# Recurrent layer of a four-layer graph network: who narrows h's upper half to f16, VectorE or ScalarE

## The diff under test

The cast of h to the upper half moves from DVE to ACT for all slots but the first two. ACT does it for the slot after its own count, between 1 - z and tanh; DVE, at the place where it had the cast, waits for it and computes the lower half as before. ACT gains a wait for h (`h_ready`) ahead of the cast, and so ahead of tanh.

```diff
+FIRST_PARTS = 2
...
+    def state_high(act, now):
+
+        if now.step == 0:
+            act.wait_ge(first.h0T_kept, now.graph // GROUP + 1)
+            act.sem_inc(passed["scalar"], 1)
+        act.wait_ge(h_ready, now.count)
+        act.wait_ge(hi_ready, now.count - 1)
+        act.sem_inc(passed["scalar"], 1)
+        nc.scalar.copy(by_graph(hp[now.s][:, 0, :]), state(now)).then_inc(hi_ready, 1)
...
         dve.wait_ge(h_ready, now.count)
         dve.sem_inc(passed["vector"], 1)
-        v.tensor_copy(by_graph(hp[now.s][:, 0, :]), state(now)).then_inc(hi_ready, 1)
+        if now.number < FIRST_PARTS:
+            v.tensor_copy(by_graph(hp[now.s][:, 0, :]), state(now)).then_inc(hi_ready, 1)
         dve.wait_ge(hi_ready, now.count)
...
         def slot(at, s, ended, j):
-            here, one = at(1), at(2)
+            here, one, following = at(1), at(2), slot_of(j + 1)
...
                     .then_inc(zc_ready, 1)
+            if following.exists and j + 1 >= FIRST_PARTS:
+                state_high(act, following)
+            if one:
                 act.wait_ge(summed, one.count)
                 a.activation(r[one.s][:, :], r[one.s][:, :], ACT.Tanh, bias=col(B_IN), scale=col(UNSCALE))\
                     .then_inc(cand_ready, 1)
```

More of the change, by code:

```diff
@@ L1528, in gru_layer @@
     h_ready = sem("h_ready")
-    passed = {e: sem(f"{e}_passed_gru") for e in ("vector", "gpsimd", "sync")}
+    passed = {e: sem(f"{e}_passed_gru") for e in ("vector", "scalar", "gpsimd", "sync")}
     back_psum = sem("back_psum")
@@ L1576, in ended_before, with slot_of @@
         return ended_at(j - back)
+    def slot_of(j):
+        return Slot(j // SLOTS, j % SLOTS // STREAMS, j % STREAMS, 0)
     def group(p, s):
```

## What the kernel has to compute

```python
def _gru_cell(m, h, w_ih, w_hh, b_ih, b_hh):
    gi = m @ w_ih.T + b_ih
    gh = h @ w_hh.T + b_hh
    i_r, i_z, i_n = jnp.split(gi, 3, axis=-1)
    h_r, h_z, h_n = jnp.split(gh, 3, axis=-1)
    r = jax.nn.sigmoid(i_r + h_r)
    z = jax.nn.sigmoid(i_z + h_z)
    n = jnp.tanh(i_n + r * h_n)
    return (1.0 - z) * n + z * h
A = (adj != 0).astype(x.dtype)
h = x
for l in range(weight.shape[0]):              # 5 steps
    m = jnp.einsum('bnd,de->bne', h, weight[l])
    agg = jnp.einsum('bij,bid->bjd', A, m)
    h = _gru_cell(agg, h, w_ih, w_hh, b_ih, b_hh)
x = x + h * mask[..., None]
```

## Where the time went without the edit

| | |
|---|---|
| median of three runs | 638.8 us (637.78 to 640.11) |
| the profiled execution's own time | 638.88 us |
| its span in the trace | 636.9 us |
| PE busy | 607.4 us, 95% |
| DVE busy | 580.8 us, 91% |
| ACT busy | 519.1 us, 82% |
| POOL busy | 400.0 us, 63% |
| DVE's cast of h to the upper half, x80 | 81.2 us, mean 1015 ns |
| DVE's lower half, x80 | 60.3 us, mean 753 ns |
| ACT's cast of T to f16 (from PSUM), x80 | 46.8 us, mean 585 ns |

### Its profile

The page is one execution under the profiler, slowest core; times in us unless marked ns, Lnnn a source line. Parts: engine busy times, 40 slices in busy tenths (PEclk is TensorE's granted clock), DMA queues, the critical chain, the costliest instruction groups (busy, mean ns, idle before and its releaser), DMA issues. The chain is left out here.

```text
span 636.9 us, 14522 instructions
## 1 busy us (share of the span) xinstructions
PE 607.4 (95%) x5070; PEld 386.6 (61%) x5070; DVE 580.8 (91%) x1390; ACT 519.1 (82%) x964; POOL 400.0 (63%) x361
## 2 busy tenths in 40 slices
PE   5899999999999999999999999999999999999994
PEld 3567778788888878555454455555455554555552
DVE  6678898989888888899989999999999999999996
ACT  3788899999999999687777787877877778787784
POOL 3456777778777877366577665555655556555564
PEclk9999999999999999999999999999999999999998
DMA  8101011110100000232322233343334334234342
GB/s 180 50 5 55 17 48 38 47 45 26 51 20 18 19 19 1 52 50 51 66 46 55 50 67 73 77 83 68 67 72 78 64 70 84 58 76 84 67 82 67
DMA packets 113642, 35.78 MB, mean 56 GB/s; under 512 B 86625, under 2 KB 113570, under 8 KB 113570
## 3 DMA queue, kind: packets, MB, share of 16 engines
q1 hardware_dynamic: 113424, 34.79, 25.6%
q10 hardware_dynamic: 146, 0.07, 0.0%
HBM read 9.67 MB, written 4.19 MB: 22 GB/s over the span
## 5 line engine op out<-in xcount | busy, mean ns | idle before, releaser
L1733 POOL TENSOR_TENSOR h0T<-r,zh 128x512 f32<-128x512 f32 x80 | 101.5, 1269 | 138.9 <-DVE r L1770 136.8
L52 PE MATMUL psum<-h_parts,gru_w 128*128 128x512 f16 x720 | 182.9, 379 | 4.4 <-DVE r L1774 4.4
L52 PE MATMUL psum<-t_parts,gru_w 128*128 128x512 f16 x720 | 181.5, 379 | 0.0
L52 PEld LDWEIGHTS psum<-h_parts,gru_w 128*128 128x128 f16 x720 | 69.3, 98 | 87.2 <-DVE r L1774 18.0
L1727 POOL TENSOR_TENSOR zh<-z,h0T 128x512 f32<-128x512 f32 x80 | 103.2, 1289 | 8.1 <-ACT z L1705 7.8
L52 PEld LDWEIGHTS psum<-t_parts,gru_w 128*128 128x128 f16 x720 | 66.7, 98 | 66.6 <-DVE t_parts L1757 7.4
L1702 ACT CAST t_parts<-psum 128x512 f16<-128x512 f32 x80 | 46.8, 585 | 61.1 <-PE psum L52 61.0
L1616 DVE CAST h_parts<-h0T 128x512 f16<-128x512 f32 x80 | 81.2, 1015 | 1.9 <-POOL h0T L1733 1.9
L1710 ACT ACTIVATE r<-r,gates_b 128x512 f32<-128x512 f32 x80 | 65.0, 812 | 14.2 <-DVE r L1761 11.1
L719 POOL TENSOR_TENSOR prob<-prob,row_max 128x512 f32<-128x512 f32 x64 | 64.5, 1040 | 10.9 <-DVE row_max L1326 10.4
L1705 ACT ACTIVATE z<-psum,gates_b 128x512 f32<-128x512 f32 x80 | 62.2, 778 | 5.8 <-PE psum L52 0.9
(11 more groups left out here) (147 smaller groups left out, 1115.3 us busy)
## 6 DMA issues: line engine op xcount, KB each, us to landing
x_all<-in_x SPq DMA_DIRECT2D x16, 256.0 KB, 4.7
adj<-in_adj SPq DMA_DIRECT2D x16, 256.0 KB, 3.0
out_x<-y SPq DMA_DIRECT2D x14, 256.0 KB, 2.5
h_nodes<-h_parts SPq DMA_TRANSPOSE x80, 3.1
out_x<-zT SPq DMA_DIRECT2D x2, 256.0 KB, 2.3
gw<-in_L_gnn_weight SPq DMA_DIRECT2D x1, 320.0 KB, 5.5
W<-in_L_gnn_W SPq DMA_DIRECT2D x2, 128.0 KB, 3.0
wi<-in_L_gnn_w_ih SPq DMA_DIRECT2D x1, 192.0 KB, 5.6
```

The costliest lines, as they stand in the source:

```text
L52: return nc.tensor.matmul(out, lhsT, rhs, start=start, stop=stop)
L1733: pool.tensor_tensor(state(now), by_graph(r[now.s][:, :]), by_graph(zh[now.s][:, :]), ALU.add)\
```

## On the chip

The kernel needs nearly the same time, 0.46% less.

The changed kernel took 635.35 us (median of 5 runs, 635.05 to 636.28) against 638.41 us of the kernel before (median of 5, 637.78 to 640.11): ratio 0.9954, 95% interval 0.9939 to 0.9968, or 3.06 us less. Its profiled execution took 636.28 us, with a span of 634.4 us.

The account below looks back on a forecast made before the run. The prediction took PE to bound the recurrent layer from 400 to 600 us. From 638.8 us it took 3 us of first-round gain and added 1 us of loss: 636.8 us, range 634.3 to 639.6 us.

Parts of the forecast that it names:

- PE bounds the steady slots: Recurrent layer, 400 to 600 us: PE is busy for all 200 us, so sparing DVE buys 0 us there.
- looked for it in the first round: First round: leftovers of the earlier layers overload DVE, and PE waits 4.4 us for r * h_n; the gain lies there.
- about 3 us of PE's waits given back: First round: about 3 us of PE's 4.4 us of waits for DVE's r * h_n come back.
- some 0.6 us more on ACT against 1.2 us less on DVE: First round: this exchange of work per slot should give back about 3 us of PE's 4.4 us of waits.
- 1 us on ACT's waiting for POOL's late h: Where POOL is late with h, ACT waits with tanh, r and T's cast behind it: 1 us lost.
- ACT's cast was put at 0.6 us: Steady slot: ACT's new cast takes about 0.6 us, estimated from its cast of T at 0.59 us.
- the upper half was expected 1.7 us ahead of T's cast: Steady slot: the upper half is there at about 426.1 us, where DVE's cast ended at 426.70.
- ACT's remaining room: Steady slot: ACT idles 0.70 us ahead of T's cast, leaving about 0.1 us after the new cast.
- The case on the slow side: ACT's 0.1 us of room is missing: 78 slots each stretch about 0.05 us, about 641 us; chance of slower 0.14.

## Looking back

### Why the prediction was right in direction, and where its sizes were off

**What sets the pace.** The prediction held that PE bounds the steady slots, so that DVE's relief buys nothing there. That is what happened: from 400 to 600 us PE was busy for 200.0 us before and 199.8 after, while DVE fell from 197.0 to 161.5 us. With ACT casting from the second round on alone the kernel took 638.50 us, ratio 1.0003 (0.9991 to 1.0014).

**Where the gain lies.** The prediction looked for it in the first round, and it was there. The main cause of the 3.06 us is DVE's time in the first of the four rounds: leftovers of the earlier layers kept DVE full, and its product r * h_n came late to PE. With ACT casting in the first round alone the kernel took 635.21 us against 638.38 before, as good as the full change's 635.35. With DVE made to narrow h once more in those slots, beside ACT, it took 639.10 us, and PE's waits for r * h_n were back at 3.7 us. So the freed DVE time is the cause, and the earlier upper half is not.

**The gain was sized too small.** The prediction had about 3 us of PE's waits given back. PE's waits for r * h_n from 255 to 375 us fell from 4.4 to 0.8 us, 3.6 us. The step that was off was "some 0.6 us more on ACT against 1.2 us less on DVE" giving back 3 us of 4.4: it set ACT's longer work against DVE's shorter work as if both lay on one path. ACT was busy for 5.59 of the 10 us from 330 to 340 us before and for 8.21 after, and PE's busy time there rose from 7.76 to 9.42 us all the same. What ACT passed on to PE shows where its own work came late: 0.6 us of waiting for the copy `zT` of an earlier layer, and 0.2 us in the slot before it.

**The loss was in the right place, and most of it came back.** The prediction put 1 us on ACT's waiting for POOL's late h. Such waits came to 3.3 us in six cases, and only the longest cost PE much: it lost 1.1 us in slot 14, where ACT waited 1.79 us with tanh, the copy `zT` and T's cast behind it. With that one slot's cast left on DVE, the cast of T came on time again (4.37 us after the last instead of 6.07), and still the kernel took 635.05 us, not measurably less: 0.9 of the 1.1 us saved went in the next slot, where PE's wait for DVE was 0.93 us instead of 0.23. By PE's starts the late h costs 0.2 us net at slot 20 and 0.3 us at slot 79, not 1. That is the other term that was off; a lost stretch was counted at full price although a second overload stood right behind it.

**The steady slot.** ACT's cast was put at 0.6 us and took 0.61; the upper half was expected 1.7 us ahead of T's cast and came 1.73 us ahead. ACT's remaining room was put at about 0.1 us, the idle 0.70 us less the cast's whole length, and was 0.35 us. Tanh starts 0.50 us after the cast's start, before its 0.61 us are over, and 0.15 us of the cast falls into time in which tanh had stood waiting for DVE's sum. The case on the slow side, that ACT has no room, was further off than the prediction allowed.

**The sum.** Forecast 2.0 us net, from 638.8 to 636.8; the trace shows 2.7 us in slot 20 and 2.5 us at the end, the medians 3.06 us. The medians carry something that the change does not touch: in the profiled executions the recurrent layer's first neighbour matmuls started at 259.21 us in the kernel before, at 259.18 in the changed one, and at 257.99 and 257.84 in two variants that do the same up to there. One place stays open: 0.36 us of what was won by slot 69 goes in slot 70, where PE waits for a transposed tile of h. PE's row of the changed kernel's timeline there:

```profile
579.39 0.61 PE L53 MATMUL psum<-edges,h_nodes 128*128 128x128 f16 x8 [0.20 <-DMA h_nodes<-h_parts]
```

The row shows a wait of 0.20 us for the tile. Its DMA transpose, issued at 574.63 us, landed 4.6 us later, where the median of the 80 is 3.1 us. With ACT casting in the first round only, that transpose took 3.3 us (3.4 in the kernel before) and slot 70 loses nothing; in the kernels in which ACT casts in the steady slots it took 4.5 to 4.7 us. So the loss comes with ACT's casts there, through this one transpose. A store of 256 KB follows it 1.3 us behind, but the stores as close behind at 505, 523, 594 and 612 us left their transposes at 3.1 us, so the cause stays open.

### What to carry to other kernels

Moving an instruction off a full engine pays only in the stretch where that engine makes the bounding engine wait; count the bounding engine's waits there, and take them as a bound for the gain (here 4.4 us of waits, of which 2.7 us net were won). Work put on an engine with idle time in the slot cost little by its length here; what cost was the wait that it brought ahead of that engine's other work. A delay removed just ahead of a second bottleneck was mostly handed to that bottleneck (0.9 of 1.1 us), so neither may be counted at full price.

### What the runs showed of the hardware

DVE's busy time was not all work. Its cast of h took 0.40 to 0.43 us where POOL was idle and 1.21 us in most slots, where POOL was multiplying z * h. In the steady slot of the kernel before, POOL's product ran from 425.15 for 1.27 us, to 426.42, and the cast, begun at 425.49, ended at 426.70, 0.28 us behind it. Each of the kernel's casts that took over 0.6 us ended 0.27 to 0.30 us behind an instruction of POOL. The Trainium skill, page "SBUF — State Buffer", section "Who interferes with whom", says that a DVE op in a two-port mode and a GpSimd op exclude each other for a whole instruction; these lengths agree. No row names the mode in which the cast ran. So some 0.8 us of the 1.2 us that the change took off DVE was standing, and DVE's 197 of 200 us overstated its load.

The standing can move to another instruction. In the changed kernel's timeline, at an overloaded slot:

```profile
328.67 0.68 DVE L1633 TENSOR_TENSOR h_parts<-h0T,h_parts 128x512 f16<-128x512 f32 x1
328.72 1.75 POOL L1745 TENSOR_TENSOR zh<-z,h0T 128x512 f32<-128x512 f32 x1
...
329.28 1.75 DVE L1788 TENSOR_TENSOR r<-r,zc 128x512 f32<-128x512 f32 x1
```

DVE's product with 1 - z, which reads two tiles in SBUF and takes 0.69 us elsewhere, takes 1.75 us beside POOL's z * h and ends 0.56 us after it. POOL's own instruction, begun 0.05 us after DVE's lower half, takes 1.75 us where it has 1.27 us in a steady slot. Over the whole kernel the mean of DVE's product with 1 - z rose from 698 to 751 ns, and that of the lower half from 753 to 813 ns, which is 4.2 us and 4.8 us over 80 of each. ACT's cast never showed this: 610 to 632 ns in all 78.
